# Softmax probabilities split in query layout and transposed by DMA, in one decoder-like kernel on one core

### What does this kernel compute?

```python
q = (hidden_states @ q_proj_w.T).reshape(B, Q, NUM_HEADS, HEAD_DIM).transpose(0, 2, 1, 3)
...
q = rmsnorm(q, q_norm_w)
...
scores = jnp.einsum('bhqd,bhkd->bhqk', q, k) * scale + attention_mask
attn = jax.nn.softmax(scores.astype(jnp.float32), axis=-1).astype(q.dtype)
out = jnp.einsum('bhqk,bhkd->bhqd', attn, v)
out = out.transpose(0, 2, 1, 3).reshape(B, Q, NUM_HEADS * HEAD_DIM)
return out @ o_proj_w.T
```

### What was edited?

Before the transposition, DVE multiplies a unit by the reciprocal of its row sum and by 1024, ACT copies it to f16 (high part), and Pool subtracts (low part); high and low part lie side by side in one of eight buffers p_nat. One DMA transpose per unit turns both at once into pT, of which there are four (two groups, two halves of a group). PE has no transposes left in attention; the values of a group's first half are multiplied between units 4 to 7 of group g+1 and those of its second half between units 0 to 3 of group g+2, with a tail of three half groups behind the last score. DVE takes the reciprocal of unit k-1 and then masks unit k, where before it took that of unit k-2. The query projection has four buffers q_nat in place of two, and its squares go to PSUM. The ring's slots are used by pT and p_nat during attention, so that the weights behind the first of the output projection are loaded at its end. The cut of the second output weight is made behind the last group.

```diff
-        q_square = at(112, 2 * 512, F32).rearrange("p (s n) -> p s n", s=2)
         q_all = at(124, 2 * G * REP * S, F16)
-        q_nat = [at(116 + 2 * s, 2 * D, F16) for s in range(2)]
+        q_nat = [at(112 + 2 * s, 2 * D, F16) for s in range(4)]
         wq_hi = [at(188 + 8 * s, ITEM, F16) for s in range(2)]
         wq_lo = [at(192 + 8 * s, ITEM, F16) for s in range(2)]
-        pT_hi = [at(188 + 8 * s, KT * 512, F16).rearrange("p (k n) -> p k n", k=KT) for s in range(2)]
-        pT_lo = [at(192 + 8 * s, KT * 512, F16).rearrange("p (k n) -> p k n", k=KT) for s in range(2)]
+        p_nat = [at(kib, 2 * S2, F16) for kib in (96, 98, 100, 102, 112, 114, 116, 118)]
+        pT = [at(kib, 2 * KT * 512, F16).rearrange("p (x n) -> p x n", x=2 * KT) for kib in (88, 188, 196, 16)]
...
-                sp.dma_start_transpose(heads[:, :, (t % QT) * P:(t % QT + 1) * P], q_nat[t % 2]).then_inc(
-                    q_landed[t % 2], 16)
+                sp.dma_start_transpose(heads[:, :, (t % QT) * P:(t % QT + 1) * P], q_nat[t]).then_inc(
+                    q_landed[t], 16)
             def q_group(kv, par):
-                load_item(WQ + kv + 2, par)
+                if not (isinstance(kv, int) and kv == KV - 1):
+                    load_item(WQ + kv + 2, par)
                 for t in range(T):
                     turn_q(kv, t)
             q_group(0, 0)
             q_group(1, 1)
-            with sp.Fori(1, 4) as m:
+            with sp.Fori(1, 3) as m:
                 q_group(2 * m, 0)
                 q_group(2 * m + 1, 1)
-            load_item(WQ + KV + 2, 0)
-            load_item(WQ + KV + 3, 1)
+            q_group(6, 0)
+            q_group(7, 1)
+            def turn_p(g, par, u):
+                if u % 4 == 0:
+                    wait(sp, pv_done, 2 * g + u // 4 - 3)
+                sp.wait_ge(p_lo, 8 * g + u + 1)
+                sp.dma_start_transpose(pT[2 * par + u // 4][:, :, (u % 4) * P:(u % 4 + 1) * P], p_nat[u]).then_inc(
+                    p_landed[u], 16)
+            sp.wait_ge(cut_lo, C * (WO + 1))
+            for g in range(G):
+                for u in range(8):
+                    turn_p(g, g % 2, u)
+            for u in range(4):
+                sp.wait_ge(p_landed[u], 16 * G)
+            load_item(WO + 1, 1)
+            sp.wait_ge(pv_done, 2 * G - 3)
+            load_item(WO + 2, 0)
             sp.wait_ge(masked, 8 * G)
             sp.wait_ge(pv_done, 2 * G)
             sp.dma_start(bias_f, bias_in).then_inc(bias_loaded, 16)
             sp.dma_start(sort_c, sort_in).then_inc(sort_loaded, 16)
+            load_item(WO + 3, 1)
...
-                nc.gpsimd.tensor_tensor(q_nat[t % 2][:, D:2 * D], xn[:, t % 2, :], q_nat[t % 2][:, 0:D],
+                nc.gpsimd.tensor_tensor(q_nat[t][:, D:2 * D], xn[:, t % 2, :], q_nat[t][:, 0:D],
                                         ALU.subtract).then_inc(q_cut_lo, 1)
             with pool.Fori(0, KV) as kv:
...
                     q_lo_part(kv, t)
-            def normalise(k, u):
-                pool.wait_ge(inverted, k + 1)
-                nc.gpsimd.tensor_tensor(xn[:, u % 4, :], xn[:, u % 4, :],
-                                        inv_p[:, u % 4:u % 4 + 1].broadcast_to([P, S2]),
-                                        ALU.mult).then_inc(p_ready, 1)
+            def p_lo_part(k, u):
+                pool.wait_ge(p_hi, k + 1)
+                nc.gpsimd.tensor_tensor(p_nat[u][:, S2:2 * S2], xn[:, (u + 2) % 4, :], p_nat[u][:, 0:S2],
+                                        ALU.subtract).then_inc(p_lo, 1)
             with pool.Fori(0, G) as g:
                 for u in range(8):
-                    normalise(8 * g + u, u)
+                    p_lo_part(8 * g + u, u)
...
-                norm_square(16 + 4 * kv + t, t % 2, q_square, bank[Q_BANKS[t]], eps_q, Q_SCALE / HD)
+                norm_square(16 + 4 * kv + t, t % 2, bank[2 + t % 2], bank[Q_BANKS[t]], eps_q, Q_SCALE / HD)
...
+            def p_hi_part(g, u):
+                act.wait_ge(p_ready, 8 * g + u + 1)
+                wait(act, p_landed[u], 16 * g)
+                if isinstance(g, int) and g == 0:
+                    if u < 4:
+                        act.wait_ge(cut_lo, C * WO)
+                    else:
+                        act.wait_ge(q_landed[u - 4], 16 * KV)
+                nc.scalar.activation(p_nat[u][:, 0:S2], xn[:, (u + 2) % 4, :], ACT.Copy).then_inc(p_hi, 1)
             def attend(g, u):
                 k = 8 * g + u
...
+                act.wait_ge(masked, k + 1)
+                nc.scalar.activation(xn[:, (u + 2) % 4, :], xn[:, (u + 2) % 4, :], ACT.Exp, bias=nmax[:, u % 4:u % 4 + 1],
+                                     scale=-1.0, accum_out=psum_p[:, u % 4:u % 4 + 1]).then_inc(exped, 1)
+                if u:
+                    p_hi_part(g, u - 1)
+                elif not (isinstance(g, int) and g == 0):
+                    p_hi_part(g - 1, 7)
+                if u % 4 == 0 and not (isinstance(g, int) and g < 2):
+                    o_hi_part(g - 2, u // 4)
+            for g in range(2):
+                for u in range(8):
+                    attend(g, u)
             with act.Fori(2, G) as g:
                 for u in range(8):
                     attend(g, u)
-            for u in range(8):
-                attend(G, u)
-                if u >= C:
-                    o_cut(1, 1, [u - C])
+            p_hi_part(G - 1, 7)
+            o_hi_part(G - 2, 0)
+            o_hi_part(G - 2, 1)
+            o_hi_part(G - 1, 0)
+            for u in range(4, 8):
+                act.wait_ge(p_landed[u], 16 * G)
+            o_cut(1, 1)
             o_hi_part(G - 1, 1)
...
-                if not (isinstance(m, int) and m < 2):
-                    dve.wait_ge(q_landed[t % 2], 16 * (2 * kv + t // 2))
-                nc.vector.tensor_scalar(q_nat[t % 2][:, 0:D], xn[:, t % 2, :], 1.0, None, ALU.mult).then_inc(q_cut_hi, 1)
+                wait(dve, q_landed[t], 16 * kv)
+                nc.vector.tensor_scalar(q_nat[t][:, 0:D], xn[:, t % 2, :], 1.0, None, ALU.mult).then_inc(q_cut_hi, 1)
...
+            def invert(k, v):
+                dve.wait_ge(exped, k + 1)
+                nc.vector.reciprocal(inv_p[:, v % 4:v % 4 + 1], psum_p[:, v % 4:v % 4 + 1]).then_inc(inverted, 1)
+            def normalise(k, v):
+                dve.wait_ge(inverted, k + 1)
+                nc.vector.tensor_scalar(xn[:, (v + 2) % 4, :], xn[:, (v + 2) % 4, :], inv_p[:, v % 4:v % 4 + 1],
+                                        P_SCALE, ALU.mult, ALU.mult).then_inc(p_ready, 1)
             def attend(g, u):
                 k = 8 * g + u
...
+                first = isinstance(g, int) and g == 0
+                dve.wait_ge(scored, k + 1)
+                wait(dve, p_lo, k - 3)
+                if first and u == 0:
+                    dve.wait_ge(mask_loaded, 16)
+                if first and u in (2, 3):
+                    dve.wait_ge(q_cut_lo, T * KV - 3 + u)
+                if not (first and u == 0):
+                    invert(k - 1, u + 7)
+                nc.vector.tensor_tensor_reduce(xn[:, (u + 2) % 4, :], bank[u % 4][:], mask[:, u % 2, :], -1.0, BIG,
+                                               ALU.add, ALU.min, nmax[:, u % 4:u % 4 + 1]).then_inc(masked, 1)
+                if not (first and u == 0):
+                    normalise(k - 1, u + 7)
+                if u % 4 == 1 and not (isinstance(g, int) and g < 2):
+                    o_lo_part(g - 2, u // 4)
+            for g in range(2):
+                for u in range(8):
+                    attend(g, u)
             with dve.Fori(2, G) as g:
                 for u in range(8):
                     attend(g, u)
-            for u in range(8):
-                attend(G, u)
-                if u >= C:
-                    o_cut(1, 1, [u - C])
+            invert(8 * G - 1, 7)
+            normalise(8 * G - 1, 7)
+            o_lo_part(G - 2, 0)
+            o_lo_part(G - 2, 1)
+            o_lo_part(G - 1, 0)
+            o_cut(1, 1)
             o_lo_part(G - 1, 1)
...
+            def score(g, u):
+                wait(pe, masked, 8 * g + u - 3)
+                at_ = u // 2 * S + u % 2 * P
+                three(bank[u % 4][:], [((q_part(g, 0, at_, P), q_part(g, 1, at_, P)),
+                                        (kT_flat[0][:, bass.ds(g * S2, S2)],
+                                         kT_flat[1][:, bass.ds(g * S2, S2)]))]).then_inc(scored, 1)
+            def values(g, par, pair, c):
+                turned = pT[2 * par + pair]
+                if c == 0:
+                    for u in range(4 * pair, 4 * pair + 4):
+                        pe.wait_ge(p_landed[u], 16 * (g + 1))
+                    wait(pe, o_lo, 2 * g + pair - 1)
+                off = g * S2 + c * P
+                mm = three(bank[6 + pair][:], [((v_flat[0][:, bass.ds(off, P)], v_flat[1][:, bass.ds(off, P)]),
+                                                (turned[:, c, :], turned[:, KT + c, :]))],
```

(70 more changed lines are left out.)

### What did one profiled run look like?

How to read it: one execution, slowest core, us unless ns; L and a number is a source line. 1 busy time by engine, 2 the same in 40 slices (tenths; PEclk the granted TensorE clock), 3 DMA queues, 4 the chain that set the end, 5 groups by cost and what they waited for, 6 DMA issues and landing times.

```text
span 685.1 us, 12135 instructions
## 1 busy us (share of the span) xinstructions
PE 639.6 (93%) x3281; PEld 327.0 (48%) x3282; DVE 488.3 (71%) x1114; ACT 406.6 (59%) x1115; POOL 246.1 (36%) x203
## 2 busy tenths in 40 slices
PE   4979999999997989977999999999999999995997
PEld 1435544444443434434666666666666444443443
DVE  4896976576668776857888888888888555377423
ACT  4757335645554766666788888888888444342201
POOL 0480014444401444546556566665656000003000
PEclk9999999999999999998999999999999999997899
DMA  7911104344211677683000000000000354610001
GB/s 233 416 63 61 63 0 155 122 186 153 107 61 21 145 165 194 157 211 93 1 1 0 0 0 0 0 0 0 0 0 0 145 207 166 240 62 0 1 1 62
DMA packets 44428, 59.79 MB, mean 87 GB/s; under 512 B 35176, under 2 KB 35304, under 8 KB 40560
## 3 DMA queue, kind: packets, MB, share of 16 engines
q1 hardware_dynamic: 44400, 59.45, 27.2%
HBM read 50.00 MB, written 1.05 MB: 75 GB/s over the span
## 4 chain that ended last, share of the span: by engine, by line
PE 59%; issue 17%; DVE 12%; POOL 6%; ACT 4%; DMA 1%; SPq 0%; POOLq 0%; DVEq 0%; ACTq 0%
PE bank L1276 47%; PE bank L1486 8%; POOL arena L449 5%; PE bank L1577 1%; DMA arena<-in_stream 1%; DVE arena L1033 1%; DVE arena L982 1%; DVE arena L974 1%; PE bank L1611 1%; DVE arena L1030 1%; DVE arena L940 1%; POOL arena L459 1%; DVE arena L994 1%; DVE arena L797 1%; DVE arena L860 1%
## 5 line engine op out<-in xcount | busy, mean ns | idle before, releaser
L1276 PE MATMUL bank<-arena 128*128 128x512 f16 (+1 forms) x2448 | 563.4, 383 | 29.2 <-DVE arena L817 10.7
L1276 PEld LDWEIGHTS bank<-arena 128*128 128x128 f16 (+1 forms) x2448 | 238.9, 98 | 294.2 <-issue 23.5
L459 POOL TENSOR_TENSOR arena<-arena,inv_p 128x512 f32<-128x512 f32 x128 | 133.2, 1042 | 86.4 <-DVE inv_p L1111 86.4
L1124 DVE SCALAR_TENSOR_TENSOR arena<-bank,arena 128x512 f16<-128x512 f32 x128 | 87.9, 687 | 28.4 <-PE bank L1276 13.9
L787 DVE SCALAR_TENSOR_TENSOR arena<-arena 128x512 f16<-128x512 f32 (+1 forms) x104 | 72.3, 748 | 38.4 <-ACT arena L484 38.3
L707 ACT ACTIVATE arena<-bank 128x512 f16<-128x512 f32 x128 | 76.3, 596 | 38.3 <-PE bank L1486 38.2
L712 ACT ACTIVATE arena<-arena,nmax 128x512 f32<-128x512 f32 x128 | 91.9, 718 | 6.9 <-DVE nmax L1130 6.1
L484 ACT ACTIVATE arena<-arena 128x512 f16<-128x512 f32 (+1 forms) x104 | 57.7, 616 | 50.3 <-PE bank L1276 38.2
L1130 DVE CUSTOM_DVE_ANT_0 arena<-bank,arena 128x512 f32<-128x512 f32 x128 | 87.0, 680 | 0.8 <-POOL arena L449 0.8
L1486 PE MATMUL bank<-ident,arena 128*128 128x128 f32 x512 | 77.9, 275 | 2.9 <-POOL arena L459 2.8
L1486 PEld LDWEIGHTS bank<-ident,arena 128*128 128x128 f32 x512 | 64.3, 142 | 29.4 <-POOL arena L459 5.4
(11 more groups left out here) (145 smaller groups left out, 456.6 us busy)
## 6 DMA issues: line engine op xcount, KB each, us to landing
arena<-in_stream SPq DMA_DIRECT2D x28, 1024.0 KB, 4.9
arena<-in_ffn_scale SPq DMA_DIRECT2D x11, 768.0 KB, 4.7
arena<-in_ffn_int SPq DMA_DIRECT2D x11, 512.0 KB, 3.3
arena<-in_stream SPq DMA_DIRECT2D x8, 256.0 KB, 5.9
arena<-in_nat SPq DMA_DIRECT2D x2, 1024.0 KB, 9.9
arena<-in_x SPq DMA_DIRECT2D x1, 1024.0 KB, 7.5
out<-arena SPq DMA_DIRECT2D x4, 256.0 KB, 2.2
arena<-in_mask SPq DMA_DIRECT2D x1, 512.0 KB, 3.3
```

The source lines that it names most:

```text
L459: nc.gpsimd.tensor_tensor(xn[:, u % 4, :], xn[:, u % 4, :], inv_p[:, u % 4:u % 4 + 1].broadcast_to([P, S2]), ALU.mult).then_inc(p_ready, 1)
L1124: nc.vector.scalar_tensor_tensor(pT_lo[pair][:, :, cols], bank[4 + w % 2][:].rearrange("p (k n) -> p k n", k=KT), P_SCALE, pT_hi[pair][:, ...
L1276: mm = nc.tensor.matmul(out_ap, w, m, start=start and n == 0, stop=stop and n == 3 * len(pairs) - 1, skip_group_check=True)
```

### How long did it take before?

| | before |
|---|---|
| time, median of 3 runs | 687.63 us (687.08 to 687.74) |
| the profiled execution's own time | 686.84 us |
| its span | 685.1 us |
| PE / DVE / ACT / Pool busy | 639.6 / 488.3 / 406.6 / 246.1 us |
| exp of a unit, ACT line 712 | 718 ns, and 193 ns to read the row sum |
| mask and maximum of a unit, DVE line 1130 | 680 ns |
| low part of a unit, DVE line 1124 | 687 ns |
| f32 to f16 copy of 512 columns, ACT line 484 | 616 ns |
| f32 to f16 cast of 512 columns, DVE line 1053 | 479 ns |
| low part of a query tile, Pool line 449 | 1407 ns |
| f16 matmuls of 512 columns in the output projection, 560 to 600 us | 187 in 40.00 us |
| start of the last unit's mask; first matmul of the output projection | 527.99 us; 533.12 us |

### What was predicted before the run?

The prediction took a closed loop of DVE and ACT to bound attention at 1.72 us per unit. Units +2, end +4, query projection -9 and start of attention -3 summed to -6: 682 us, range 669 to 698.

### Faster or slower?

Slower: a run takes 1.5% more time than it did.

The changed kernel takes 698.0 us (697.14 to 698.43, 4 runs) beside 687.68 us (687.08 to 688.59) for the kernel before in the same session: a ratio of 1.0147, 95% interval 1.013 to 1.0165. It is slower by 10.3 us, a small difference but one whose direction the interval leaves in no doubt. The profiled execution has a span of 696.6 us, 11.5 us more than that of before.

The account below looks back on a forecast made before the run.

Parts of the forecast that it names:

- strongest way to end slower: Attention: a unit takes 1.82 us through slow DMA transposes or contention, 128 units cost +15 us, 695 us; slower had 0.32.
- closed loop: Attention, DVE and ACT: mask, exp, reciprocal, next mask take 1.67 us without queueing.
- Normalising (0.48 us, by the cast) fits behind the mask: Attention, DVE: scaling a unit takes 0.48 us, like the cast, and fits after the mask.
- I take 1.72 us per unit, so 128 units cost +2 us: Attention: each unit takes 1.72 us, output pieces included, so all 128 cost +2 us.
- 0.1 to 0.3 us for the piece: Attention: output pieces add some 0.1 to 0.3 us twice a group.
- The query part: Query projection: four buffers remove DVE's 22.7 us of stalls, PE gains about 9 us; start of attention gains about 3 us.
- The end: After the last mask: about 9.5 us to the output projection where 5 were needed, +4 us.
- landing of 3.2 us: End of attention: the last unit's DMA transpose lands in 3.2 us, part of the 9.5 us after its mask.
- The saving on PE: Attention, PE: without transposes PE has 0.4 us to spare per unit, which is not kept.
- the rival: Attention: 1.82 us per unit, because DMA transposes of 256 KB lag or contention lengthens the loop; 695 us; slower had 0.32.

### Why was the prediction wrong?

The forecast was 682 us, a gain of 6; measured were 698.0 us, a loss of 10.3. Its strongest way to end slower, a unit at 1.82 us because the DMA transposes don't keep up or contention lengthens the loop, at 695 us, is near what came about: a unit took 1.86 us, by contention, and the DMA transposes had no part in it.

**The main cause: DVE's normalise waits for Pool's subtraction.** Both go over SBUF, and the normalise, as a tensor_scalar from SBUF to SBUF, didn't run beside Pool's tensor_tensor. It took 0.48 us where it began outside a subtraction and 0.62 to 1.26 us in the 64 cases of 128 where it began inside one, 846 ns on the mean; each of the 64 ended 0.28 us after the subtraction. Between the first and the last mask the kernel took 236.2 us in place of 218.0, which is 18.2 us and more than the whole loss: 10.8 us had been gained ahead of it. Cutting the subtraction to 64 of 512 columns, which leaves out a part of the result, brought the normalises back to 0.48 us and this stretch to 221.5 us; the kernel took 681.8 us, by the ratios to the kernel before some 14 us less than the changed one. Keeping the subtraction whole and reading the normalise's second factor from PSUM gave 744 ns in every unit, no waits, 226.5 us for the stretch and 688.1 us for the kernel, some 8 us less. So 10 to 15 of the 18 us are this wait and what it drags along; most of the rest is the closed loop, below.

The Trainium skill says so too, on the page "SBUF — State Buffer", section "Who interferes with whom": tensor_scalar can enter a mode that holds the port pair shared with GpSimd (Pool), whoever issues first has it for the whole instruction and the other blocks, and a DVE instruction with at most one SBUF input outside these modes does not contend. The trace agrees: the normalise was held until 0.28 us after the end of Pool's instruction in one form, 741 to 748 ns in the other. That 0.28 us is less than the 0.48 us of a normalise alone, so what it does before Pool ends the traces don't show.

**The step that failed** was "Normalising (0.48 us, by the cast) fits behind the mask", and with it "I take 1.72 us per unit, so 128 units cost +2 us". The wait of the normalise for Pool was put at nothing. It measured some 0.75 us in every second unit and, with what it drags along, 14.7 of the 18.2 us. The 0.48 us was the mean of a cast in the query projection, and that mean already mixed two kinds:

```profile
L1053 DVE TENSOR_SCALAR arena<-arena x32: 426/428/676, 217.9 to 309.4; 128x512 f16<-128x512 f32 x32
```

In the trace 17 of the 32 casts met nothing and took 0.43 us. The other 15 began near the end of Pool's subtraction for the tile before, took up to 0.68 us, and each ended 0.28 us after it. The sign was larger in another line of the kernel before, the low part of the weights, which reads two operands from SBUF:

```profile
L787 DVE SCALAR_TENSOR_TENSOR arena<-arena x104: 676/683/1646, 20.6 to 608.9; 128x512 f16<-128x512 f32 x80, 128x512 f32 x24
```

Seven of these began inside Pool's subtraction for the queries, and they are the ones of 1.64 us. I did not look at it. I had Pool's 1.4 us in hand and compared them only with the length of a unit, not with what runs on DVE at the time.

The price of a late normalise isn't its 0.75 us in full. In units without an output piece it hides behind the exp and costs 0.09 us (1.82 against 1.73 us). In the two units of eight with an output piece (the values of half a group, moved out of PSUM by ACT and DVE), ACT's copy and the piece stand before the next exp, and a unit took 2.11 us on the mean, up to 2.17. With the wait gone (Pool's subtraction short) such a unit took 1.75 us, where the forecast had added 0.1 to 0.3 us for the piece.

**The closed loop was right.** The prediction said that DVE takes the reciprocal of a unit, which waits for its exp, before the mask of the next, and that this way sets the pace. I read 1.67 us for it and took 1.72 with the pieces; it was 1.73 in a unit without a piece, and with the wait for Pool gone the step was 1.744 us (221.5 / 127), 3.5 us over the old 218.0 where I had +2. The size came near because one term was too short and the other too long. With the subtraction short, letting DVE mask first took a step to 1.54 us and the kernel to 656.9 us. But the same reordering with the subtraction whole ended at 739.5 us, because nearly every normalise then met a subtraction (1273 ns on the mean): normalise, copy, subtraction, next normalise is a second closed way, 2.17 us long. In the changed kernel the same wait struck only every second unit, for a late normalise makes its own subtraction late, and the next normalise begins before it.

**The query part was right in its sum.** I gave it -9 us for the projection and -3 for the start of attention; the traces show -10.8 us up to the first mask. DVE's 22.7 us of stalls are gone, and PE's idle time before the first score fell from 4.77 to 0.64 us. The kernel before with this part alone took 675.2 us beside 686.3 us in its session, 10.6 us less by the ratio. No other stretch of the changed kernel gained more than 0.7 us.

**The end came out near its number by luck.** +4 us were forecast, as 9.5 us from the last mask to the output projection where 5 were needed, and +4.8 us were measured. But the 9.5 us held four steps of values and the 5 us did not: it took 7.7 us before and 12.5 us after. Nor was the landing of 3.2 us what ended the wait. PE could start its last 24 matmuls of values only at 539.77, when DVE had moved out an output piece that stood behind the last unit's normalise and copy. It had been idle for 3.35 us, and the first fourteen came 0.43 us apart, at a granted clock of 0.50 (1.2 GHz), where they are 0.22 us apart at full clock. The last unit had landed at 543.4 us, before its values were reached at 544.8. What the slow clock cost is some 2 us, an estimate: at full clock the first twelve would have been done at 542.4, and the landing would have set the rest.

**The saving on PE was rightly given as worth nothing.** It had 37 us less to do, and its share of the chain fell from 59% to 28%. The DMA transposes, the other half of the rival, were innocent: they kept up with one per 1.54 us.

### What carries over to other kernels?

Before an elementwise step moves from one of DVE and Pool to the other, look at what runs on the other at that moment, and price the step by a row in which both are busy; a mean that lies far above the minimum of its own line is the sign. Where they must overlap, give the DVE instruction one SBUF input and a PSUM operand, though it be slower by itself (0.74 against 0.48 us), or shorten Pool's. Here that was not enough to pay for the change: with it the kernel took 688.1 us beside 686.7 for the one before, and the query part alone took 675.2. Look for all closed ways through the engines (a chain of waits that comes back to its start one unit later) before one of them is opened: freeing the mask alone cost 43 us, freeing it after the wait for Pool was gone brought 26. And before two times are subtracted, see that both end at the same event.

### What did the runs show of the hardware that was not expected?

A blocked DVE instruction is shown as running: in the mask-first kernel DVE was busy for 98% of the stretch, of which more than a third was waiting (1273 ns for a normalise that takes 482 ns alone). The wait works in both directions: the 64 subtractions of Pool that began during a normalise of the changed kernel took 1.26 to 1.35 us, the other 64 took 1.15 to 1.17 us. A DMA transpose of 256 KB, 128 x 1024 f16 from SBUF to SBUF, costs 1.40 us of all 16 DMA engines, some 190 GB/s (0.91 of their time at one per 1.54 us), and lands 3.0 to 4.0 us after its issue; 128 of them beside four busy engines stretched no exp (720 ns, 718 before) and no mask (674 ns, 680 before).
